# Layout changes by DMA instead of TensorE in a fused attention and FFN kernel

### What does this kernel compute?

```python
def reference(z, ...):                       # z: (1, 2048, 128), float32
    x = z
    x = x + 0.5 * ffn(layernorm(x))          # hidden 384, silu(gate) * up, dequantised weights
    x = x + attention(layernorm(x))
    x = x + 0.5 * ffn(layernorm(x))
    return x

def attention(z):                            # 16 heads, d_k = d_v = 64
    q = z @ wq @ fcq_w + fcq_b               # likewise k and v
    scores = einsum('bihd,bjhd->bhij', q, k) / sqrt(64)
    out = einsum('bhij,bjhd->bihd', softmax(scores), v)
    return out.reshape(b, n, 1024) @ fco_w + fco_b
```

### Which lines change?

Queries are taken with the core's two token tiles alternating: column 2p + u of a head is token p of tile u. Every operand of TensorE that takes one tile of 128 queries (the maxima, the output products, the last sums) therefore reads every second column. Shifts go from shift_parts into the two rows of QL by four DMAs, each of 128 pieces of two numbers; row sums go from the copied sums into moved_sums, one token per partition, by four DMAs alike, and VectorE adds and inverts them in the output job. The transposes of both and the copy into shift_rows are gone, but for the sums of the last block. CATCH_UP goes from 4 to 1: the number of cycles that take five maxima in place of four. The sums are copied out of PSUM behind the last two maxima of a double cycle in place of ahead of them.

```diff
@@ -56,12 +56,13 @@
 WARM_WAIT = 3
 SCORE_ROWS = DK + 2
 SUM_ROWS = DK
+SHIFT_MOVES = SUM_MOVES = 4 * 16
 GEN_BANKS = 4
 HANDED_RING = 8
 MAX_BANKS = 3
 UNITS_PER_CYCLE = 4
 EARLY = 2
-CATCH_UP = 4
+CATCH_UP = 1
 SHIFT_STAGES = 6
 STAGES_PER_UNIT = 2
 HEAD_COLUMNS = EMBED + 2
@@ -182,18 +183,6 @@
     return units_of(cycle) + units_of(cycle + 1)
 
 
-def shifts_due(cycle):
-
-    g, c = divmod(cycle, CPB)
-    return [("nm", g + 1)] if c == CPB - 1 and g + 1 < BLOCKS else []
-
-
-def sums_due(cycle):
-
-    g, c = divmod(cycle, CPB)
-    return [("sums", g - 1)] if c == 1 and g >= 1 else []
-
-
 def products_due(cycle):
 
     g, c = divmod(cycle, CPB)
@@ -223,8 +212,7 @@
 
 def jobs_of(cycle):
 
-    return (shifts_due(cycle) + maxima_behind(cycle, UNIT_SLOTS[0]) + sums_due(cycle)
-            + maxima_behind(cycle, *UNIT_SLOTS[1:8]) + products_due(cycle) + maxima_behind(cycle, UNIT_SLOTS[8]))
+    return (maxima_behind(cycle, *UNIT_SLOTS[0:8]) + products_due(cycle) + maxima_behind(cycle, UNIT_SLOTS[8]))
 
 
 JOBS = [job for cycle in DOUBLE_CYCLES for job in jobs_of(cycle)] + [("out", BLOCKS - 1), ("sums", BLOCKS - 1)]
...
@@ -331,6 +318,7 @@
         bv_products = Pl[:, 2:4, :].rearrange("p r n -> p (r n)").bitcast(F32).rearrange("p (c e) -> p c e", e=EMBED)
         qsum = sb("qsum", [P, TPB])
         rsum = sb("rsum", [P, TPB])
+        moved_sums = sb("moved_sums", [P, 2, TPB])
 
         banks = ctx.enter_context(nc.psum_tensor("banks", [P, 8, QB], F32))
         S = [banks[:, 0:2, :], banks[:, 2:4, :]]
...
@@ -405,6 +394,14 @@
 
         def queries_of(g, a):
             return slice(QB * g + OWN * a, QB * g + OWN * (a + 1))
+
+        def every(tensor, start):
+
+            return tensor[:, start:start + OWN_TILES * (P - 1) + 1:OWN_TILES]
+
+        def first_of(q):
+            a, u = divmod(q, OWN_TILES)
+            return OWN * a + u
 
         def hidden_banks(k, n):
 
@@ -452,10 +449,27 @@
                         sp.dma_start(QQ[half(1 - a), queries_of(i, a)].bitcast(F32),
                                      QQ[half(a), queries_of(i, a)].bitcast(F32)).then_inc(queries_written[i], 16)
 
+            def move_shifts(g):
+
+                sp.wait_ge(shift_ready, g + 1)
+                for part in range(2):
+                    for a in range(2):
+                        sp.dma_start(QL[DK + part:DK + part + 1, queries_of(g, a)].bitcast(F32),
+                                     shift_parts[:, part, OWN_TILES * a:OWN_TILES * (a + 1)]
+                                     ).then_inc(shift_written, 16)
+
+            def move_sums(g):
+
+                sp.wait_ge(sums_copied, g + 1)
+                for part in range(2):
+                    row = DK + 32 * part
+                    for a in range(2):
+                        sp.dma_start(moved_sums[:, part, OWN_TILES * a:OWN_TILES * (a + 1)],
+                                     fo_u[row:row + 1, QB + OWN * a:QB + OWN * (a + 1)]).then_inc(sums_moved, 16)
+
             for g in range(1, BLOCKS):
-                sp.wait_ge(job_free, JOB_INDEX["nm", g] + 1)
-                sp.dma_start(QL[DK:DK + 2, QB * g:QB * (g + 1)].bitcast(F32), shift_rows[:, g % 2, :]
-                             ).then_inc(shift_written, 16)
+                move_shifts(g)
+                move_sums(g - 1)
 
             wait_emptied(sp, "D2", 0)
             sp.dma_start(out.rearrange("o (t p) d -> p (o t) d", p=P), OUT[:, :, :]).then_inc(stored, 16)
@@ -620,7 +634,8 @@
                     full = take(act, what, i)[:, 0:TPB * DK].rearrange("p (t d) -> p t d", d=DK)
                     nc.scalar.copy(values(i, 0), full).then_inc(hi_ready, 1)
                 elif what == "TQ":
-                    nc.scalar.copy(TQ[0:DK, :], take(act, what, i)[0:DK, 0:OWN]).then_inc(free_of(what, i), 1)
+                    nc.scalar.copy(TQ[0:DK, :].rearrange("k (p u) -> k u p", u=OWN_TILES), take(
+                        act, what, i)[0:DK, 0:OWN].rearrange("k (u p) -> k u p", u=OWN_TILES)).then_inc(free_of(what, i), 1)
                 elif what == "fkT":
                     full = take(act, what, i).rearrange("p (c d) -> p c d", d=DK)
                     act.wait_ge(const_ready, 7)
@@ -779,6 +794,9 @@
                     done = nc.vector.tensor_reduce(shift[:, :, 1].bitcast(F32R), shift[:, :, 0:1], AXX, ALU.max,
                                                    negate=True)
                 elif stage == 4:
+                    if g >= 2:
+
+                        dve.wait_ge(shift_written, SHIFT_MOVES * (g - 1))
                     done = nc.vector.tensor_reduce(shift_parts[:, 0, :].bitcast(F32R), shift[:, :, 0:1], AXX, ALU.max)
                 elif stage == 5:
                     done = total(shift_parts[:, 1, :], shift[:, :, :])
...
@@ -900,20 +920,17 @@
 
             def job(kind, n):
                 full = job_banks[JOB_INDEX[kind, n] % 2]
-                if kind == "nm" and n >= 3:
-                    dve.wait_ge(shift_written, 16 * (n - 2))
-                dve.wait_ge(job_full, JOB_INDEX[kind, n] + 1)
                 if kind == "max":
+                    dve.wait_ge(job_full, JOB_INDEX[kind, n] + 1)
                     last = maximum(*n, full)
-                elif kind == "nm":
-                    last = nc.vector.tensor_copy(shift_rows[:, n % 2, :], full[0:2 * TPB, 0:P])
-                elif kind == "sums":
-                    last = row_sums(full)
                 elif kind == "out":
 
-                    dve.wait_ge(job_free, JOB_INDEX["sums", n] + 1)
+                    dve.wait_ge(sums_moved, SUM_MOVES * (n + 1))
+                    link(nc.vector.reduce_sum(qsum[:, :], moved_sums[:, :, :].rearrange("p r t -> p t r"), AXX))
+                    link(nc.vector.reciprocal(rsum[:, :], qsum[:, :]))
                     if n == 0:
                         dve.wait_ge(x_biased, OWN_TILES)
+                    dve.wait_ge(job_full, JOB_INDEX[kind, n] + 1)
                     last = add_products(full)
                 last.then_inc(job_free, 1)
 
@@ -949,12 +966,8 @@
                     lo_share(t)
 
             for cycle in DOUBLE_CYCLES:
-                for due in shifts_due(cycle):
-                    job(*due)
                 for _, unit in maxima_behind(cycle, UNIT_SLOTS[0]):
                     unit_job(unit)
-                for due in sums_due(cycle):
-                    job(*due)
                 for _, unit in maxima_behind(cycle, *UNIT_SLOTS[1:8]):
                     unit_job(unit)
                 share(2 * cycle)
@@ -966,10 +979,10 @@
                     job(*due)
                 if cycle < LAST_DOUBLE:
                     share(2 * cycle + 2)
+                for _, unit in maxima_behind(cycle, UNIT_SLOTS[8]):
+                    unit_job(unit)
                 if block_ends(cycle + 1):
                     copy_sums((cycle + 1) // CPB - 1)
-                for _, unit in maxima_behind(cycle, UNIT_SLOTS[8]):
-                    unit_job(unit)
                 if cycle < LAST_DOUBLE:
                     share(2 * cycle + 3)
             share(STEPS - 2)
@@ -1020,8 +1033,7 @@
             def score_tile(full, block_, unit):
 
                 chunk, tile = divmod(unit, TPB)
-                row = QB * block_ + P * tile
-                return nc.tensor.matmul(full, QQ[:, row:row + P], KK[:, tokens(chunk)], start=True, stop=True)
+                return nc.tensor.matmul(full, every(QQ, QB * block_ + first_of(tile)), KK[:, tokens(chunk)], start=True, stop=True)
 
             def around(what, i):
                 own = columns_of(what, i)
...
@@ -1187,7 +1199,7 @@
                     if g == 0:
                         wait_emptied(pe, "nm", 0)
                     else:
-                        pe.wait_ge(shift_written, 16 * g)
+                        pe.wait_ge(shift_written, SHIFT_MOVES * g)
                     if ("qp", g) in VECTOR_QUERIES:
                         wait_emptied(pe, "qp", g)
                     else:
@@ -1215,13 +1227,10 @@
                     if unit == 0:
                         pe.wait_ge(queries_written[block_], 16 * 2)
                     last = score_tile(full, block_, unit)
-                elif kind == "nm":
-                    pe.wait_ge(shift_ready, n + 1)
-                    last = transpose(full[0:2 * TPB, 0:P], shift_parts[:, :, :].rearrange("p a t -> p (a t)"))
                 elif kind == "sums":
                     pe.wait_ge(sums_copied, n + 1)
                     for q in range(TPB):
-                        last = nc.tensor.transpose(full[:, P * q:P * q + SUM_ROWS], sums[:, P * q:P * (q + 1)],
+                        last = nc.tensor.transpose(full[:, P * q:P * q + SUM_ROWS], every(sums, first_of(q)),
                                                    ident[DK:P, DK:P])
                 elif kind == "out":
                     pe.wait_ge(u_copied, n + 1)
@@ -1229,7 +1238,7 @@
                         if n == BLOCKS - 1 and q == OWN_TILES:
```

(11 more changed lines are left out.)

### What did one profiled run look like?

One profiled execution on the slowest core, in us unless ns is written; L12 is line 12 of the kernel. 1 busy time (PEld: TensorE's weight loads), 2 busy tenths in 40 slices (PEclk: granted clock), 3 DMA queues, 4 the chain that ended last, 5 costly groups with the idle time before them and its releaser, 6 DMA issues.

```text
span 241.8 us, 4389 instructions; the slowest of 8 cores (239.4 to 241.8 us)
## 1 busy us (share of the span) xinstructions
PE 231.6 (96%) x1573; PEld 153.5 (63%) x1573; DVE 158.7 (66%) x382; ACT 175.8 (73%) x252; POOL 163.3 (68%) x128
## 2 busy tenths in 40 slices
PE   7899999999889999999999999999999999999975
PEld 7879878677555556556665755666565565455474
DVE  1598867998776777557676755776576565353552
ACT  3388988877956779497687948759794886989411
POOL 6436843909797687697958859796795975867010
PEclk9999999999979999999999999999999999999999
DMA  5960001233100000000000000000000000000000
GB/s 124 262 126 4 1 3 43 54 79 67 24 0 0 1 3 0 1 3 1 0 3 0 0 5 0 0 3 1 0 3 1 0 3 0 1 5 0 0 3 23
DMA packets 6926, 5.11 MB, mean 21 GB/s; under 512 B 1127, under 2 KB 6456, under 8 KB 6904
## 3 DMA queue, kind: packets, MB, share of 16 engines
q1 hardware_dynamic: 5960, 4.24, 7.7%
q10 hardware_dynamic: 944, 0.59, 0.9%
HBM read 3.09 MB, written 0.13 MB: 13 GB/s over the span
## 4 chain that ended last, share of the span: by engine, by line
PE 86%; DVE 9%; issue 1%; ACT 1%; DMA 1%; POOLq 0%; POOL 0%; DVEq 0%; ACTq 0%
PE banks L1024 14%; PE banks L1248 12%; PE banks L1272 11%; PE banks L1200 11%; PE banks L1201 10%; PE banks L1016 5%; DVE pm L803 5%; PE banks L1282 4%; PE banks L1088 3%; PE banks L995 3%; PE banks L1232 3%; PE banks L1112 2%; PE banks L1124 2%; DVE Pl L926 1%; PE banks L1140 1%
## 5 line engine op out<-in xcount | busy, mean ns | idle before, releaser
L519 POOL TENSOR_TENSOR Pl<-work,Ph 128x1024 f16<-128x1024 f32 (+1 forms) x63 | 124.1, 1994 | 33.4 <-ACT work L685 33.3
L803 DVE TENSOR_REDUCE pm<-banks 128x1 f32<-128x512 f32 x128 | 85.7, 688 | 27.5 <-PE banks L1024 27.1
L675 ACT ACTIVATE Ph<-banks 128x1024 f16<-128x1024 f32 x64 | 65.7, 1027 | 33.5 <-PE banks L1201 33.4
L685 ACT ACTIVATE work<-banks 128x1024 f32<-128x1024 f32 x63 | 64.7, 1028 | 0.0
L1024 PE MATMUL banks<-KK,QQ 128*128 128x512 f32 x128 | 60.1, 495 | 2.0 <-DVE pm L803 1.4
L1200 PE MATMUL banks<-QQ,KK 128*128 128x512 f32 x128 | 52.1, 407 | 1.3 <-DMA QL<-shift_rows 0.5
L1201 PE MATMUL banks<-QL,K 66*128 66x512 f32 x128 | 50.6, 395 | 0.0
L1248 PE MATMUL banks<-Ph,TT 128*128 128x512 f16 x128 | 39.0, 392 | 0.0
L1024 PEld LDWEIGHTS banks<-KK,QQ 128*128 128x128 f32 x128 | 23.4, 192 | 21.0 <-DVE pm L803 7.7
L1272 PE MATMUL banks<-Pl,TT 128*32 128x512 f16 x256 | 31.0, 381 | 0.0
L1275 PE MATMUL banks<-Pl,ones 128*32 128x512 f16 x128 | 30.9, 381 | 0.0
(11 more groups left out here) (141 smaller groups left out, 292.5 us busy)
## 6 DMA issues: line engine op xcount, KB each, us to landing
X<-in_z SPq DMA_DIRECT2D x4, 256.0 KB, 7.4
QQ<-QQ SPq DMA_DIRECT2D x16, 64.0 KB, 2.0
fo_u<-in_fco_w SPq DMA_DIRECT2D x1, 512.0 KB
K<-KK SPq DMA_DIRECT2D x4, 128.0 KB, 2.2
fq<-in_fcq_w SPq DMA_DIRECT2D x1, 256.0 KB, 4.7
fk<-in_fck_w SPq DMA_DIRECT2D x1, 256.0 KB, 5.1
fv<-in_fcv_w SPq DMA_DIRECT2D x1, 256.0 KB, 5.6
w_int<-in_w_gate ACTq DMA_DIRECT2D x1, 192.0 KB, 4.8
```

What stands on the lines that cost most here:

```text
L519: nc.gpsimd.tensor_tensor(Pl[:, t % RING, part], Pf[:, t % 2, part], Ph[:, t % RING, part], ALU.subtract).then_inc(lo_ready, 1)
L675: nc.scalar.activation(Ph[:, t % RING, :].rearrange("p (k q) -> p k q", k=KPS), scores, ACT.Exp)
L685: nc.scalar.activation(Pf[:, t % 2, :].rearrange("p (k q) -> p k q", k=KPS), scores, ACT.Exp).then_inc(exp_done, 1)
L803: return nc.vector.reduce_max(pm[:, block_ % 2, tile, chunk:chunk + 1], full, AXX)
```

### What were the times without the change?

| what | value |
|---|---|
| median of three runs | 243.63 us |
| profiled execution, its own time | 243.59 us |
| its span, slowest core (all cores) | 241.8 us (239.4 to 241.8) |
| granted TensorE clock, cores 0 to 7 | 0.993 to 1.000 |
| busy: TensorE (PE) | 231.6 us, 96% |
| busy: ScalarE (ACT) | 175.8 us, 73% |
| busy: GpSimd (POOL) | 163.3 us, 68% |
| busy: VectorE (DVE) | 158.7 us, 66% |
| chain that ended last | PE 86%, DVE 9% |
| between 100 and 120 us, busy | PE 19.89, DVE 13.68, ACT 15.70, POOL 16.00 us |
| between 180 and 200 us, busy | PE 19.89, DVE 11.91, ACT 15.05, POOL 16.02 us |
| sum transposes, L1224 | x32, 3.7 us, mean 235 ns |
| shift transposes in the loop, L995 | x7, 1.9 us, mean 272 ns |
| maxima, L1024: product, weight load | x128, mean 495 ns, mean 192 ns |

### Did it help?

Run time went up by 7.3%.

The change makes the kernel slower. The median of four runs is 261.39 us (259.81 to 261.68), against 243.64 us for the kernel before in the same comparison; the ratio is 1.0733, with a 95% interval from 1.0665 to 1.0801. The forecast was 250.5 us with a range up to 256, so the direction was right and the size was not: 17.8 us came where 7 were expected.

A forecast was written before the change was run, and what follows sets the result against it. The prediction took TensorE to bound the kernel in the attention stage. From 243.6 us, less 6 us saved, plus 13 us of waits, it summed to 250.6 us and predicted 250.5 us, range 241 to 256.

The forecast's parts named there:

- The saving of 6 us: TensorE's queue: seven groups of sum transposes and seven shift transposes removed, 5.5 us, plus perhaps 0.1 us a block, about 6 us.
- The wait of about 2.1 us in blocks 1 to 6: TensorE before each block's first scores: shifts land near 147.2, scores due at 145.1; about 2.1 us each, 13 us in all.
- The columns read with a stride: Weight loads reading alternate columns: 192 ns against 235 ns hides a small slowdown; doubling costs over 100 ns on some 90 maxima.
- moves the end one for one: Attention stage: what leaves or stalls TensorE's queue shifts the kernel's end equally, so the waits add 13 us.
- The alternative named as strongest: Shift transfers land with the first, stall some 0.4 us a block, time 240 us; chance of faster 0.18.

### Why the direction was right and the size wrong

The main cause of the slowdown is that TensorE, which bounds the kernel, runs dry at the start of six of the eight blocks of the attention (a block is 512 query columns and lasts about 21 us). The shifts, two rows that are added to a block's scores, land 2.0 to 3.4 us after TensorE wants them, 14.0 us in all on the slowest core. Behind each of these waits that core works for some 4 us at about half its clock, which costs it another 11.5 us. With the shifts made early again (CATCH_UP back at 4) and all else of the change kept, the kernel took 238.97 us, against 261.39 us with CATCH_UP at 1. With the gaps filled by useless products, and the shifts as late as before, it took 252.67 us, and no core's mean granted clock was under 0.99.

- **The saving of 6 us was right.** It was summed, per block, from 0.4 us for a group of sum transposes, 0.38 us for a shift transpose and 0.1 us for the later copy. With the shifts early, a block in the middle of the kernel lasts 19.87 us, and before it lasted 20.87. Over the whole kernel the gain is 4.8 us between executions of like clock, and 5.8 us when the wait of 1.0 us that remains in block 1 is taken out. The medians show less (238.97 against 242.19 us, 3.2 us), because one short stretch at half clock on some core, worth 2 us, goes by the mean clocks with three of seven executions of the kernel before and with two of the three of the other that were compared.
- **The wait of about 2.1 us in blocks 1 to 6 was right.** It was worked out from the moment at which the last maximum ahead of a block is reduced, three issues at 0.55 us and a landing of 2.0 us. The trace has waits of 2.04 us in blocks 1 to 3, 2.44 and 3.35 in the next two and 2.06 in block 6. The sum was put at 13 us and was 14.0; block 7 does not wait for more than 0.4 us on any core, as forecast. The two long ones come from last transfers that took 2.39 and 3.31 us to land; why they did is open.
- **The columns read with a stride were rightly left out.** The median weight load of a maximum went from 189 to 196 ns and stays hidden behind a product of 235 ns. The Trainium skill ("SBUF — State Buffer", section "Door 1: The DMA port swizzle (why `[64,N]` ≈ `[32,N]`)") says that for float32 a stride of up to four elements is free; that fits these 7 ns at a stride of two.
- **What failed is the step from the wait to the time.** The prediction said that what stalls TensorE's queue "moves the end one for one", and added 13 us for six waits. The clock behind a wait had no term in it. In block 4 the clock is at 1.00 up to 151.14 us, TensorE idles for 2.44 us, and from 153.58 to 157.35 us the granted clock is 0.55, a mix of the full level and mostly the half one: products start every 0.43 us in place of 0.235. The missing term measured 11.5 us on the slowest core (mean granted clock 0.954) and 8.5 us on cores with 0.967, where the first wait brought no such stretch. Put together afterwards, an execution of the kernel before with every core near 1.00, less the saving, plus waits and clock, gives 241.8 - 5.8 + 14.0 + 11.5 = 261.5 us, against 261.39 measured.
- **The alternative named as strongest did not occur.** It had the four transfers landing together with the first. SyncE issues them 0.63 us apart (0.59 us and 0.04 between them), and TensorE waits for the last.
- **Neither half of the change explains the loss alone.** The later maxima in the kernel before cost about 4 us (246.1 against 242.19 us), a wait of 0.83 us a block with the clock at 1.00 behind it; the transfers with early shifts are faster than before. Together they put waits of about 2 us and more in front of TensorE. With the shifts one maximum earlier the waits were mostly 1.2 us, the clock stayed at 1.00 behind those, and the time was 250.3 us.

What is not shown is what each part of the saving gave: the transposes and the copy of the sums behind the maxima were not run apart. Nor was it tried to issue the four transfers from two engines or to join them, which might shorten the 1.8 us between the first issue and the last. And the runs do not show what decides whether a wait close to 2 us brings the half level.

### What carries over to other kernels?

A transfer replaces work of the engine that bounds only if it is started early enough; from the moment its input is ready count the issues of its group one behind the other (0.6 us each here) and then the landing of the last (2.0 us, single ones up to 3.3), and set that against the moment at which the result is due. When TensorE bounds and is made to wait, look at the granted clock behind the wait and not only at the wait: 2.04 us of idling cost 3.7 us on the cores where the clock fell behind it. Filling the gap with useless products tests how much of a loss is the clock's; moving the producer earlier removed the loss here. And look at the clock of each core before two medians are compared: one stretch at half clock on one core moved the time by 2 us.

### What did the runs show of the hardware?

- Waits of TensorE of 0.83 and 1.2 us at the change of a block, and one of 1.53 us behind filler products, left its clock at 1.00, and waits of 2.44 to 3.35 us brought the half level behind them on every core that had one. Near 2 us it went both ways: the level fell behind a wait of 1.86 us on one core, and stayed behind first waits of 2.01 to 2.07 us on five cores. After the longest wait the granted clock was 0.50 over the next 5.4 us:

```profile
178.60:184.00 5.40, 5.38 (x13) 3.66 (x13) 1.38 (x2) 1.94 (x2) 1.66 (x2) 0.50 0.00 0
```

- Short waits close together can do it too. In the kernel before, core 0 has waits of 0.84 and 0.35 us less than 2 us apart, and works at half speed behind them (1.08 us for two products that take 0.61 later on), with a granted clock of 0.86 between 66 and 78 us; the other seven cores have the same two waits and no such stretch. Executions of this kernel in which some core has a mean clock of 0.993 took 243.7 to 243.8 us, the others 241.6 to 242.2 us.

```profile
66.89 0.50 PE L1024 MATMUL banks<-KK,QQ 128*128 128x512 f32 x1 [0.84 <-DVE pm L803]
...
68.69 0.80 PE L1024 MATMUL banks<-KK,QQ 128*128 128x512 f32 x1 [0.35 <-DVE pm L803]
69.28 1.08 PE L1248 MATMUL banks<-Ph,TT 128*128 128x512 f16 x2
```

- The clock falls late: during the 2.44 us of idling the record still shows 1.00, in the longest wait, of 3.35 us, it shows 0.87 in the mean over 3.30 us, and the work that follows pays.
- Transfers of 128 pieces of 8 bytes (1 KB) took 2.0 us to land in the median, the same as those of 64 KB inside SBUF; single ones took 2.39, 2.75 and 3.31 us. In the changed kernel the waits in blocks 4 and 5 are the longest on all eight cores (2.44 to 2.98 and 2.82 to 3.35 us), so the longer landings are not an accident of one core. What makes them longer stays open.
